# Routing the last group of a mixture-of-experts decoder block in two halves

**Profiler page.** The page is one execution under the profiler, slowest core; times in us unless marked ns, Lnnn a source line. Parts: engine busy times, 40 slices in busy tenths (PEclk is TensorE's granted clock), DMA queues, the critical chain, the costliest instruction groups (busy, mean ns, idle before and its releaser), DMA issues. The chain is left out here.

```text
span 1235.0 us, 27567 instructions
## 1 busy us (share of the span) xinstructions
PE 1157.7 (94%) x8842; PEld 785.8 (64%) x8851; DVE 761.1 (62%) x2126; ACT 529.3 (43%) x1123; POOL 507.5 (41%) x718
## 2 busy tenths in 40 slices
PE   8999999999999999999898799999999999999995
PEld 3546465464554645546454466666667999999995
DVE  4555667766767577675636466667673656565653
ACT  5445454545545454544442255444523333333330
POOL 3334325244252442523421122443353556655664
PEclk9999999999999999999999999999999999999998
DMA  7233324043231441323202233435214111111110
GB/s 221 73 97 105 106 75 127 25 117 108 71 109 46 111 113 52 89 68 81 78 15 81 89 96 119 144 109 174 88 38 133 49 44 50 51 55 51 52 44 7
DMA packets 110012, 103.75 MB, mean 84 GB/s; under 512 B 29688, under 2 KB 103294, under 8 KB 109824
## 3 DMA queue, kind: packets, MB, share of 16 engines
q1 hardware_dynamic: 103632, 89.49, 25.4%
q0 software_dynamic: 5280, 12.66, 3.0%
q10 hardware_dynamic: 1040, 0.83, 0.2%
HBM read 49.41 MB, written 16.75 MB: 54 GB/s over the span
## 5 line engine op out<-in xcount | busy, mean ns | idle before, releaser
L960 ACT ACTIVATE probs<-ps_b 128x512 f32<-128x512 f32 (+2 forms) x352 | 174.5, 538 | 91.7 <-PE ps_b L1427 36.5
L583 POOL TENSOR_SCALAR_AFFINE_SELECT probs<-probs 128x512 f32<-128x512 f32 x128 | 81.6, 637 | 267.0 <-ACT probs L960 263.6
L2843 PE MATMUL ps_c<-keep_w,e_hT 128*128 x624 | 141.0, 379 | 0.0
L2843 PEld LDWEIGHTS ps_c<-keep_w,e_hT 128*128 128x128 f32 x624 | 115.7, 190 | 14.1
L702 DVE CUSTOM_DVE_ANT_0 ps_a<-ps_a,mask_qk 128x256 f32<-128x256 f32 x224 | 88.9, 450 | 18.9 <-PE ps_a L1251 18.8
L696 DVE TENSOR_REDUCE top<-ps_a 128x2 f32<-128x512 f32 (+1 forms) x112 | 74.1, 683 | 29.4 <-PE ps_a L1251 28.5
L1251 PE MATMUL ps_a<-k_rows,q_rows 96*128 96x256 bf16 (+1 forms) x512 | 84.5, 260 | 4.6 <-DVE top L702 2.7
L2804 ACT ACTIVATE e_yT<-ps_d 128x256 f32<-128x256 f32 x39 | 14.9, 383 | 171.3 <-PE ps_d L2822 171.3
L1806 ACT ACTIVATE e_w_now<-keep_w 128x1024 f32 x78 | 78.0, 1049 | 22.0 <-issue 11.8
L2832 PE MATMUL ps_a<-e_yT,e_w_now 128*128 128x128 f32 x640 | 75.9, 277 | 0.0
L1282 PE MATMUL ps_b<-q_rows,k_rows 98*128 98x256 bf16 (+1 forms) x512 | 75.3, 259 | 0.2
(11 more groups left out here) (249 smaller groups left out, 2453.0 us busy)
## 6 DMA issues: line engine op xcount, KB each, us to landing
q_rows<-parts SPq DMA_DIRECT2D x96, 128.0 KB, 2.4
k_rows<-parts SPq DMA_DIRECT2D x96, 128.0 KB, 2.4
q_rows<-q_parts SPq DMA_DIRECT2D x96, 128.0 KB, 2.4
keep_w<-in_e_w SPq DMA_DIRECT2D x16, 512.0 KB, 4.4
keep_w<-in_e_w SPq DMA_DIRECT2D x8, 1024.0 KB, 8.1
e_row<-sorted_rows SPq DMA_DIRECT2D x38, 130.0 KB, 2.1
x_in<-in_x SPq DMA_DIRECT2D x8, 512.0 KB, 4.6
x_res<-in_x SPq DMA_DIRECT2D x8, 512.0 KB, 5.1
```

What stands on the lines that cost most here:

```text
L583: nc.gpsimd.affine_select(own, own, [[0, TILES], [1, P]], ALU.is_ge, keep_zero, base=0, channel_multiplier=-1).then_inc(probs_cut.sem, 1)
L960: nc.scalar.activation(probs[:, user % 2, lo:lo + width], ps_exp[:, f % 2, 0:width], ACT.Exp).then_inc(exp_done.sem, 1)
L2843: mm = nc.tensor.matmul(ps_out[:, s, 0:D], hT[:, s, f, :], w2[:, bass.ds(e * KF * D + f * D, D)], start=(f == 0), stop=(f == KF - 1))
```

**Old kernel.**

| what | value |
|---|---|
| median of 3 runs (lowest to highest) | 1238.98 us (1237.64 to 1239.57) |
| the profiled execution: its own time, its span | 1236.71 us, 1235.0 us |
| TensorE matmuls busy over the span | 1157.7 us, 94% |
| VectorE, ScalarE, GpSimd busy | 761.1, 529.3, 507.5 us |
| mean granted TensorE clock | 0.99 |
| attention's last matmul ends, mixing's first starts | 683.86 us, 686.14 us |
| mixing's last matmul ends, the experts' first starts | 933.81 us, 936.15 us |
| 8 transposes of the mixing's opening (689.56 us) | 1.88 us |
| 8 transposes of the same size and kind at 902.86 us, clock 1.00 | 1.13 us |
| 32 matmuls of an expert step's first layer: first step, second step | 4.90 us, 3.74 us |
| rows from their store's issue to landing, after 915 us: least, median, most | 2.5, 3.5, 4.0 us |
| spare rows from issue to landing, scalar and sync queue, median | 2.7, 3.2 us |

**Computes.**

```python
# x: [8, 512, 256]
x = x + windowed_attention(layernorm(x))
x = x + cross_attention(layernorm(x), ctx)
h = layernorm(x)
y = _layer_norm(h + _mha(h, Wqkv, bqkv, Wo, bo), g1, be1)   # mixing over the batch axis
logits = y @ Wg.T
idx = argmax(logits, -1)                                   # first of equal maxima
moe = w2[idx](relu(w1[idx](y) + b1[idx])) + b2[idx]         # one expert per token
x = x + _layer_norm(y + moe, g2, be2)
```

**Modification.** For the last group alone, the logits, the choice, the ranks and the slots are made for tiles 0 and 1 first and then for tiles 2 and 3, and GpSimd stores the first two tiles' rows once the first half's slots are there. The second half's ranks start from the `next_row` that the first half left. The work banks of TensorE are taken in a new order (HALVES_FILLS). The other groups are routed whole, as before. Beside it the counts of matmuls that nobody reads change: 8 are added at the end of the attention program; at the mixing's start 14 instead of 10; in the last routing 2 instead of 3 before the last logits; at its end 54 instead of 50.

```diff
@@ -1724,6 +1724,7 @@
                     iteration(n)
                 iteration(B - 1, last=True)
                 closing(B - 1, B)
+                keep_warm(ps_max[:, 0, :], 8)
 
 
 N_CONST = 6 + 5 + 4
@@ -1746,6 +1747,7 @@
 
 
 ROUTE_FILLS = ["out0", "out1", "yT0", "yT1", "logits", "ranks"]
+HALVES_FILLS = ["out0", "out1", "yT0", "logits0", "yT1", "ranks0", "logits1", "ranks1"]
 PROJECT_FILLS = ["xT0", "xT1", "q0", "q1", "k0", "k1"]
 MIX_FILLS = ["out0", "out1", "v0", "v1", "xT0", "xT1", "q0", "q1", "yT0", "yT1", "logits", "k0", "k1", "ranks"]
 OPENING_FILLS = [f for f in MIX_FILLS if f not in ROUTE_FILLS]
@@ -1944,13 +1946,13 @@
             sig, count = {
                 "xT": (xT_ready, KD + k + 1), "q": (q_ready, KD + k + 1), "k": (k_ready, KD + k + 1), "v": (v_ready, k + 1),
                 "out": (mixed_ready, k + 1), "yT": (yT_ready, k + 1),
-                "logits": (is_best_ready, 1), "ranks": (next_row_ready, 1),
+                "logits": (is_best_ready, k + 1), "ranks": (next_row_ready, k + 1),
             }[kind]
             return sig.sem, sig.count(n, count)
 
         def work_order(n):
 
-            special = {-1: PROJECT_FILLS, 0: OPENING_FILLS, NGROUPS - 1: CLOSING_FILLS, NGROUPS: ROUTE_FILLS}
+            special = {-1: PROJECT_FILLS, 0: OPENING_FILLS, NGROUPS - 1: CLOSING_FILLS, NGROUPS: HALVES_FILLS}
             return special.get(n, MIX_FILLS) if isinstance(n, int) else MIX_FILLS
 
         def work_claim(pe, n, name):
@@ -2080,9 +2082,9 @@
                     nc.gpsimd.tensor_scalar(token[:, :], token[:, :], float(TILES * POS), None,
                                             ALU.add).then_inc(token_next.sem, 1)
 
-                def send_rows(n, tiles=range(TILES)):
+                def send_rows(n, tiles=range(TILES), part=0):
                     wait_apart(pool, pool_passed, y_ready.sem, y_ready.count(n, TILES))
-                    wait_apart(pool, pool_passed, slot_ready.sem, slot_ready.count(n, 1))
+                    wait_apart(pool, pool_passed, slot_ready.sem, slot_ready.count(n, part + 1))
                     for c in tiles:
                         nc.gpsimd.indirect_dma_start(
                             out=t["sorted"], out_offset=bass.IndirectOffsetOnAxis(ap=slot[:, (n - 1) % 2, c:c + 1], axis=0),
@@ -2114,7 +2116,8 @@
                 send_rows(NGROUPS - 1, (0, 1))
                 iteration(NGROUPS, work=False, more=False)
                 send_rows(NGROUPS - 1, (2, 3))
-                send_rows(NGROUPS)
+                for part in range(2):
+                    send_rows(NGROUPS, (2 * part, 2 * part + 1), part)
                 for sent in rows_sent:
                     pool.wait_ge(sent.sem, sent.count(NGROUPS // 2, 0))
 
@@ -2187,40 +2190,40 @@
                         nc.vector.scalar_tensor_tensor(rows[:, (n - 1) % 2, c, 0:D], mixed[:, c, :], rstd1[:, c:c + 1], be1[:, :],
                                                        ALU.mult, ALU.add).then_inc(y_ready.sem, 1)
 
-                def choose(n):
-
-                    wide = [P, TILES, E]
-                    ps = work_take(dve, n, "logits")[:, 0:TILES * E].rearrange("p (c e) -> p c e", c=TILES)
-                    nc.vector.tensor_reduce(best[:, :], ps, AX.X, ALU.max).then_inc(best_ready.sem, 1)
-                    dve.wait_ge(best_ready.sem, best_ready.count(n, 1))
-                    nc.vector.tensor_tensor(is_best[:, :, :], ps, best[:, :].unsqueeze(2).broadcast_to(wide),
+                def choose(n, own, part, name):
+
+                    wide = [P, own.stop - own.start, E]
+                    ps = work_take(dve, n, name)[:, 0:TILES * E].rearrange("p (c e) -> p c e", c=TILES)[:, own, :]
+                    nc.vector.tensor_reduce(best[:, own], ps, AX.X, ALU.max).then_inc(best_ready.sem, 1)
+                    dve.wait_ge(best_ready.sem, best_ready.count(n, part + 1))
+                    nc.vector.tensor_tensor(is_best[:, own, :], ps, best[:, own].unsqueeze(2).broadcast_to(wide),
                                             ALU.is_equal).then_inc(is_best_ready.sem, 1)
-                    dve.wait_ge(is_best_ready.sem, is_best_ready.count(n, 1))
-                    nc.vector.tensor_tensor(order[:, :, :], is_best[:, :, :], descending[:, :].unsqueeze(1).broadcast_to(wide),
+                    dve.wait_ge(is_best_ready.sem, is_best_ready.count(n, part + 1))
+                    nc.vector.tensor_tensor(order[:, own, :], is_best[:, own, :], descending[:, :].unsqueeze(1).broadcast_to(wide),
                                             ALU.mult).then_inc(order_ready.sem, 1)
-                    dve.wait_ge(order_ready.sem, order_ready.count(n, 1))
-                    nc.vector.tensor_reduce(first[:, :], order[:, :, :], AX.X, ALU.max).then_inc(first_ready.sem, 1)
-                    dve.wait_ge(first_ready.sem, first_ready.count(n, 1))
-                    nc.vector.tensor_tensor(chosen[:, :, :], order[:, :, :], first[:, :].unsqueeze(2).broadcast_to(wide),
+                    dve.wait_ge(order_ready.sem, order_ready.count(n, part + 1))
+                    nc.vector.tensor_reduce(first[:, own], order[:, own, :], AX.X, ALU.max).then_inc(first_ready.sem, 1)
+                    dve.wait_ge(first_ready.sem, first_ready.count(n, part + 1))
+                    nc.vector.tensor_tensor(chosen[:, own, :], order[:, own, :], first[:, own].unsqueeze(2).broadcast_to(wide),
                                             ALU.is_equal).then_inc(chosen_ready.sem, 1)
 
-                def slots(n):
-
-                    wide = [P, TILES, E]
-                    bank = work_take(dve, n, "ranks")
+                def slots(n, own, part, name):
+
+                    wide = [P, own.stop - own.start, E]
+                    bank = work_take(dve, n, name)
                     ps, totals = bank[:, 0:TILES * E].rearrange("p (c e) -> p c e", c=TILES), bank[:, TILES * E:(TILES + 1) * E]
-                    dve.wait_ge(next_row_kept.sem, next_row_kept.count(n, 0))
-                    nc.vector.tensor_tensor(place[:, :, :], ps, next_row[:, 0, :].unsqueeze(1).broadcast_to(wide),
+                    dve.wait_ge(next_row_kept.sem, next_row_kept.count(n, part))
+                    nc.vector.tensor_tensor(place[:, own, :], ps[:, own, :], next_row[:, 0, :].unsqueeze(1).broadcast_to(wide),
                                             ALU.add).then_inc(place_ready.sem, 1)
                     nc.vector.tensor_tensor(next_row[:, 1, :], totals, next_row[:, 0, :], ALU.add).then_inc(next_row_ready.sem, 1)
-                    dve.wait_ge(place_ready.sem, place_ready.count(n, 1))
-                    nc.vector.tensor_tensor(own_place[:, :, :], place[:, :, :], chosen[:, :, :],
+                    dve.wait_ge(place_ready.sem, place_ready.count(n, part + 1))
+                    nc.vector.tensor_tensor(own_place[:, own, :], place[:, own, :], chosen[:, own, :],
                                             ALU.mult).then_inc(own_place_ready.sem, 1)
-                    dve.wait_ge(own_place_ready.sem, own_place_ready.count(n, 1))
-                    nc.vector.tensor_reduce(slot_f[:, :], own_place[:, :, :], AX.X, ALU.add).then_inc(slot_f_ready.sem, 1)
-                    dve.wait_ge(slot_f_ready.sem, slot_f_ready.count(n, 1))
-                    nc.vector.tensor_copy(slot[:, (n - 1) % 2, :], slot_f[:, :]).then_inc(slot_ready.sem, 1)
-                    dve.wait_ge(next_row_ready.sem, next_row_ready.count(n, 1))
+                    dve.wait_ge(own_place_ready.sem, own_place_ready.count(n, part + 1))
+                    nc.vector.tensor_reduce(slot_f[:, own], own_place[:, own, :], AX.X, ALU.add).then_inc(slot_f_ready.sem, 1)
+                    dve.wait_ge(slot_f_ready.sem, slot_f_ready.count(n, part + 1))
+                    nc.vector.tensor_copy(slot[:, (n - 1) % 2, own], slot_f[:, own]).then_inc(slot_ready.sem, 1)
+                    dve.wait_ge(next_row_ready.sem, next_row_ready.count(n, part + 1))
                     nc.vector.tensor_copy(next_row[:, 0, :], next_row[:, 1, :]).then_inc(next_row_kept.sem, 1)
 
                 def iteration(n, project=True, more=True):
@@ -2249,10 +2252,10 @@
                     if more:
                         ln_statistics(n + 2)
                     if route:
-                        choose(n)
+                        choose(n, whole, 0, "logits")
                     take_output(n, 2)
                     if route:
-                        slots(n)
+                        slots(n, whole, 0, "ranks")
                     take_output(n, 3)
 
                 def last_route(n):
@@ -2262,8 +2265,9 @@
                         post_norm_statistics(n, own)
                         post_norm_scale(n, own)
                         post_norm_apply(n, k, own)
-                    choose(n)
-                    slots(n)
+                    for k, own in enumerate((first_half, second_half)):
+                        choose(n, own, k, f"logits{k}")
```

(45 more changed lines are left out.)

**Predicted.** Two handovers, attention to mixing and mixing to experts, set the time where the change acts, not any engine's total. Earlier stores 0.6, first handover 0.4, clock at the second 1.0: 2.0 us, giving 1237.0 us, 8 in 10 between 1234.8 and 1239.3.

**Outcome.** The kernel needs nearly the same time, 0.24% less.

The changed kernel took 1233.74 us (median of 6 runs, 1232.77 to 1237.38), the kernel before beside it and in the earlier runs 1237.85 us (6 runs, 1236.03 to 1239.57). The ratio is 0.9976 with a 95% interval of 0.9965 to 0.9987: 3.0 us less, 1.6 to 4.3. In a later set of runs it was 1233.69 against 1239.01 us, ratio 0.9966 (0.9953 to 0.9979), 4.2 us less.

The account below looks back on a forecast made before the run.

Parts of the forecast that it names:

- The last stores move up by 2.6 us: Mixing to experts: with two row stores sent during the other half's routing, the last issue moves up two stores, 2.6 us.
- 0.6 us net is kept, since the spare rows and ScalarE's weight copies take over: Mixing to experts: spare-row stores take over after about 1.3 us, weight copies run to 934.27 us; net gain 0.6 us.
- The second half's routing is delayed by 0.2 us: Last group's routing: the first half's small operations fit VectorE's 2.62 us idle time; 0.2 us of delay allowed.
- Two thirds of 1.5 us of clock at the second handover: Expert start: at full clock the first 32 matmuls take 3.74 instead of 4.90 us, transposes 0.3 us less; counted 1.0 us.
- The three additional matmuls at the end help with this: Mixing to experts: three more unread matmuls and the earlier start shorten TensorE's 2.3 us idle time.
- The opening matmuls save 0.4 us on the transposes: Attention to mixing: eight more matmuls fill most of the gap; 8 transposes take about 1.1 instead of 1.88 us, 0.4 counted.
- The way to a slower kernel, 1240.6 us: Both handovers wait for TensorE's fillers, delaying VectorE's statistics 1 us and experts 0.6 us, while the clock falls; slower: 0.06.

**Why the prediction was right in its direction and short in its size.**

The prediction was 1237.0 us, 2.0 us under the 1238.98 us of before, with 39% for a gain over 0.2% and 55% for a time within 0.2% of before. Measured was a ratio of 0.9976 (0.9965 to 0.9987), and 0.9966 (0.9953 to 0.9979) in a later set of runs: 3.0 and 4.2 us less. Taken from 1238.98 us, the first ratio gives 1236.0 us, inside the forecast range of 1234.8 to 1239.3 us; the measured median, 1233.74 us, lies under it, as the kernel before had itself come out lower in the added runs (1237.85 us). Both ratios lie beyond 0.2%, so the outcome held for likelier did not come.

The main cause is two things of about equal size, seen when each was put into the kernel before by itself. Routing the last group in halves alone took off 1.9 us (ratio 0.9985, 0.9973 to 0.9998): in its profile the handover to the experts no longer waits for GpSimd, and TensorE's clock does not fall there. The unread matmuls around the handover from attention to mixing alone took off 2.2 us (ratio 0.9982, 0.9970 to 0.9993): the clock is low for less of an execution, mean granted clock 0.9929 against 0.9905. Both together with the four closing matmuls left out took off 4.8 us (ratio 0.9961, 0.9947 to 0.9976).

**The last stores move up by 2.6 us: right.** Against the last slots the last row store was issued 2.63 us behind them instead of 5.21.

**Of that, 0.6 us net is kept, since the spare rows and ScalarE's weight copies take over: the bound was right, the account of the wait was not.** The missed term is GpSimd's own closing. Before, once the rows had landed, its closing DRAIN (the instruction with which each engine ends a program) took 2.68 us and ended at 935.9 us, 1.6 us behind ScalarE's at 934.3. The forecast set the landed rows, at 932.9 us, against ScalarE's copies, at 934.27 us, and left the DRAIN out. With the halves alone GpSimd's ended 1.8 us ahead of ScalarE's, ScalarE held the handover, and the first expert matmul came 10.86 us behind the last slots instead of 11.7 to 12.4 us: 0.8 to 1.6 us, by one execution of each kernel. In the changed kernel a part of this was given back, because TensorE then waited for the first expert rows: from the last slots to the experts' first layer it took 13.34 and 13.36 us in its two profiles, 14.09 before and 12.23 with the halves alone. Its 0.7 us there lie near the forecast's 0.6 us, but by a larger gain at the handover and a wait behind it that the forecast did not have.

**The second half's routing is delayed by 0.2 us: wrong in sign.** From the start of the unread matmuls behind the last output projection to the last slots it took 11.34 us instead of 11.56. The second half's own chain, from its first choice operation to its slots, took 2.07 us instead of 2.28, on half as many tiles. The first half's choice and slots did fit into VectorE's idle time.

**Two thirds of 1.5 us of clock at the second handover: right.** TensorE's idle time there was 2.34 us before and 1.74 us with the opening matmuls alone, and both times the clock fell to 0.50 and the first 32 expert matmuls took 4.90 and 5.37 us. In the other six profiles it idled 0.30 to 0.73 us, the clock stayed at 1.00, and they took 3.84 us, about 1.05 us less than in the kernel before.

**The three additional matmuls at the end help with this: superfluous.** The halves alone already shorten the idle time to 0.73 us. With 54 instead of 50, TensorE itself is the last to finish, and the experts start at 11.29 instead of 10.86 us behind the slots, 0.43 us later. Only without the halves do the 54 pay, 1.5 us (ratio 0.9988, 0.9979 to 0.9998), by the same clock.

**The opening matmuls save 0.4 us on the transposes: this step failed.** The eight transposes took 1.88 us before, and 1.73 or 1.74 us in the five profiles that had the clock at 1.00 there, not 1.1: they wait for VectorE in any case. Without the opening matmuls, from the mixing's first matmul to the projections it took 5.91 us in a kernel that had the clock at 1.00 until the last 0.4 us of that time, and 5.90 us in one whose clock fell at its start (6.04 in the profile of before). So by these profiles at most 0.13 us was to be had. With the opening matmuls and no fall at all the opening took 20.26 us instead of 19.91 to 20.05: they cost about 0.35 us, since TensorE became the last to finish at the handover. Where the fall came a few microseconds later, over the projections, it cost 1.7 us (8.83 instead of 7.13 us for 16 matmuls); that happened in two of the four profiles with the opening matmuls and in one of the four without.

What the opening matmuls gave, the forecast had no term for: less time at the low clock over the whole execution (a fall, below, is a stretch at 0.50 between stretches at 1.00). They raised the mean granted clock by 0.0024, which over 1235 us is 3.0 us of full-speed time, more than one low stretch costs. Which stretches went is not shown, since their places are known only for the one profiled execution of each kernel. They come and go in the body of the mixing: with the same halves, from the first scores to the last slots, it took 222.87 and 223.21 us with two falls, 221.85 and 221.86 us with one and 220.21 us with none, 1.0 to 1.6 us each. But the four profiles with the opening matmuls have 2, 1, 0 and 2 falls in the body and the four without 2, 1, 2 and 1, so these profiles do not show that the matmuls spare them; and why a busier opening should spare falls 20 or 110 us later is open.

On the places of the falls, the Trainium skill, "TensorE: Matmul & The Clock Gate", section "What's actually happening", says that the point at which the clock first rises to full speed varies from run to run of one kernel, because the clock gate's phase is not reset when a kernel starts. It says so of the rise; for the falls, the traces show that their places vary too: the changed kernel's clock fell at 656, 693, 714 and 803 us in one profile and only at 798 us in the other.

**The way to a slower kernel, 1240.6 us: half of its mechanism is real.** Both handovers do wait for TensorE's last matmul, but by 0.35 and 0.43 us, not 1.0 and 0.6, as other engines were nearly as late.

**What to carry to other kernels.**

At a handover that all engines pass, list when each one's last operation ends, its closing DRAIN included, before pricing an earlier store: the gain is at most the distance to the second latest (here 1.6 us), not the time by which the store moves (2.6 us). Then look at what the next program waits for first: here the load of the first expert rows took back a part. Unread matmuls that bridge an idle time of TensorE should end just ahead of the engine that holds the handover; a few more turn TensorE into the holder (0.43 us here). Where times of one kernel spread over several microseconds, read the mean granted clock of each execution beside its time, and compare profiles by stages.

**What the runs showed of the hardware.**

- GpSimd's closing DRAIN took 2.681 us in each of the eight profiles, ScalarE's 0.18 to 1.52 us, as long as its last copies still ran, and TensorE's lasted until its queued matmuls were done.
- The clock fell at the second handover after 2.34 and 1.74 us of idle TensorE and not after 0.73 or 0.30 us. A long idle time does not settle it: TensorE idles 2.13 us near 710 us in all eight profiles, and the clock fell just behind it in four. It fell within the mixing, at no handover, in seven of the eight, and twice in the attention program, ahead of every edit.
- A low stretch of the clock costs next to nothing or 1.7 us, by what lies under it: over unread matmuls and transposes that wait for VectorE, the way to the projections took 5.90 us against 5.91 at full clock; over projections back to back, 16 matmuls took 8.83 us against 7.13.
- With both the halves and the opening matmuls the first expert rows arrived later: 1.99 to 2.06 us from the first expert matmul to the first layer, in all three such profiles, against 1.37 us with either alone. The load of these rows was issued later behind the last slots, 9.41 to 9.94 us against 8.71 with the halves alone. What delayed it is open.
